# GpSimd compares the sources of layer 3; VectorE's compared row of that layer stands in PSUM

## Chip, cores and metric

The kernel runs on one core of a Trainium2 chip. The time is that of one execution on the device, in microseconds (us). TensorE multiplies matrices and writes to PSUM (eight banks); VectorE (DVE in the profile) and ScalarE (ACT) work element by element, GpSimd (POOL) too; SyncE (SP) issues transfers. All of them wait for each other by counting semaphores.

## What is computed

A graph of 12500 nodes with 32 features and 412500 edges (sorted by target) passes through four layers. Each layer adds something to `x` and normalises the rows:

```
x = ln(x + segment_sum(x[src], dst))                                  # layer 0
x = ln(x + gine(x, edge_attr))   # only the last of its five rounds counts; msg = relu(x[src] + edge_attr)
x = ln(x + segment_sum(x[dst] * edge_weight, src) @ weight)           # layer 2
gate = sigmoid(x[src] @ w_src + x[dst] @ w_tgt + bias)                # layer 3
norm = deg[src]**-0.5 * deg[dst]**-0.5                                # 0 where deg is 0
x = ln(x + segment_sum((norm * gate)[:, None] * x[src], dst))
```

## The kernel before, in words

**The sort stage.** The edges are cut into 52 chunks of 128 x 62. Each chunk's edges are sorted into a table of 128 rows by 98 columns of slots: the column of a slot is the low part of the source node, and what is kept per slot is the rest of the source's number (`lo`) and the target's distance from the chunk's first target (`dl`). GpSimd writes the edges' records to tables in DRAM with indirect transfers (line 645), 62 per chunk, each chunk behind two small copies (lines 641 and 642). It goes on with that while layers 0 and 1 run. VectorE makes the comparisons and ranks (lines 758 to 798).

**Gather and scatter by matmul.** A block is 14 of a chunk's 98 columns, so each layer's sweep has 52 x 7 = 364 blocks (layer 0 has its own, smaller blocks). A sweep is a loop of turns with 14 blocks each (two chunks), 25 times, and one more turn written out behind it: `sweep` at line 354. For each block a one-hot table is made, whose column for a slot has its one in the row of the slot's source, and TensorE multiplies it with the node features, which are split in three bf16 parts. That is the gather. The messages are split in three bf16 parts again, and a second one-hot table (of targets, 256 wide) as the moving operand adds them up in PSUM. That is the scatter.

**Layer 3** (`sum_gated`, which has a part on each engine, and `load_lo3` and `load_dl` on SyncE). Per block:
- SyncE fetches the row of `lo` (into `lo_bc3`) and the row of `dl` (into `dl_bc`), broadcast over 128 partitions, seven blocks ahead. It issues the next fetch into a buffer when the tables made from it are counted in `hot_t_made[3]` (line 566).
- VectorE makes three tables in `make_hots` (line 1043): `hot_t3` of the sources from `lo_bc3` (line 1046) and the two halves of `hot_td` of the targets from `dl_bc` (line 936). Each compares 1792 elements with the partition's number. There are two buffers, so VectorE first waits until TensorE has gathered the block two before (`gathered[3]`).
- TensorE's `gather` (line 1569) waits for the three, and for each of 14 column groups does three matmuls with `hot_t3` (line 1575) and two with `hot_td` (line 1578).
- VectorE adds up the logits (line 1055), ScalarE makes the gate of it (line 1320), VectorE multiplies the gathered features with it (`take`, line 1060), and ScalarE and VectorE split the product in three parts (lines 1325, 1077, 1335, 1087).
- VectorE makes the target table `hot_d3` (line 921) by comparing 14 numbers with a row of 1 to 256, each value held twice. In layers 0 and 1 that row is read from bank 5 of PSUM (`far_d`, copied there at lines 953 and 969), in layer 3 from `iota_d` in SBUF.
- TensorE's `sum_block` (line 1488) does the scatter: 14 matmuls of 256 columns.

**The order on VectorE** is written out by hand in the loop of lines 1072 to 1087: take of block b+1, left of b (line 1077), logits of b+2, the target table of b, the three tables of b+4, in the second block of each chunk the last chunk's sums are added to `agg3` (line 945), and the last part of the message of b (line 1087). On TensorE it is: gather of b+3, then the scatter of b. GpSimd has no work in layers 2 and 3; its program ends with a wait for the flag that chooses between this fast path and a general one.

## Time and profile before

| | us |
|---|---|
| Median of 3 runs | 8900.81 |
| Lowest and highest run | 8882.67, 9409.65 |
| Profiled execution | 8893.98 |
| Its span, first to last instruction | 8892.1 |

| Engine | busy us | share of the span |
|---|---|---|
| TensorE, matmul | 6226.5 | 70% |
| TensorE, weight load | 5789.8 | 65% |
| VectorE | 7434.3 | 84% |
| ScalarE | 2237.0 | 25% |
| GpSimd | 3358.3 | 38% |

The stages follow each other: the sort up to about 1380 us, layer 0 to 2450, layer 1 to 4800, layer 2 from 4870 to 6460, layer 3 from 6571 to 8755. The shares are means over them. For one stage the profile is asked for a window of time: busy time of each engine in it, the groups of its instructions, or the instructions one by one. A line of the source names a group; the profile leaves out the numbers of buffers, so `hot_t3` reads `hot_t` and `msg3` reads `msg_z`. Operations of VectorE overlap their neighbours a little, so the distance from start to start is shorter than a duration.

### The profile page before, as it was taken

Reading aid. Unit: us, or ns where it says so; the run is one execution under the profiler, and the core shown is the slowest. Engines: PE = TensorE matmul, PEld = TensorE weight load, DVE = VectorE, ACT = ScalarE, POOL = GpSimd, SP = SyncE. Lnnn points to the kernel's source line nnn. Section 1 sums busy time; section 2 is a strip of 40 time slices with the busy share of each in tenths; the row PEclk is TensorE's granted clock in tenths of the full one; section 3 lists DMA queues with packets and bytes.
Section 4 is the critical chain, followed back from the end, with each engine's and each line's share of the span. In section 5 each row is a group of like instructions: output and inputs, shape, how many; then the busy total and the mean of one; then the engine's idle time right before and its main releaser. Section 6 shows DMA issues by size and latency. Waiting matters only on the chain.

```text
span 8892.1 us, 285800 instructions
## 1 busy us (share of the span) xinstructions
PE 6226.5 (70%) x120824; PEld 5789.8 (65%) x120824; DVE 7434.3 (84%) x9535; ACT 2237.0 (25%) x5024; POOL 3358.3 (38%) x3346
## 2 busy tenths in 40 slices
PE   5777777998856666666666777777747777776774
PEld 4666666888845555555555777777746666666664
DVE  8999999999776666766675888888989999998994
ACT  2333333555312111211121222222211111111110
POOL 5777777777777777777600000000000000000000
PEclk8888888999867676766676898998967777778776
DMA  8991116777545555555431333333334444444451
GB/s 141 177 172 27 27 26 163 195 194 195 137 135 139 139 138 137 144 137 135 127 120 65 112 111 111 113 111 112 109 107 153 153 153 160 154 152 153 158 158 34
DMA packets 1018776, 1152.59 MB, mean 130 GB/s; under 512 B 569669, under 2 KB 764421, under 8 KB 1017351
## 3 DMA queue, kind: packets, MB, share of 16 engines
q1 hardware_dynamic: 716445, 656.04, 27.9%
q10 hardware_dynamic: 198120, 425.38, 17.0%
q0 software_dynamic: 103168, 54.68, 2.7%
q8 instruction: 970, 15.89, 0.7%
q14 instruction: 73, 0.60, 0.0%
HBM read 985.75 MB, written 149.95 MB: 128 GB/s over the span
## 4 chain that ended last, share of the span: by engine, by line
POOL 32%; DVE 31%; issue 21%; PE 8%; DMA 2%; DVEq 2%; SPq 2%; ACT 1%; ACTq 1%; POOLq 0%
POOL slot_table L645 31%; DVE hot_td L936 8%; DVE hot_d L921 7%; PE banks L1488 3%; DVE left L1016 2%; DVE left L1077 2%; DVE total L1060 2%; DMA slot_table<-recs,idx_now 2%; PE banks L1542 2%; DVE msg_z L1087 2%; DVE hot_t L1046 1%; PE banks L1426 1%; DVE hot_d L1033 1%; SPq L416 1%; DVE total L1003 1%
## 5 line engine op out<-in xcount | busy, mean ns | idle before, releaser
L645 POOL DMA_INDIRECT slot_table<-recs,idx_now x3224 | 3307.7, 1026 | 984.6 <-issue 953.2
L1488 PE MATMUL banks<-hot_d,msg 128*96 128x256 bf16 x10192 | 1706.0, 328 | 816.4 <-DVE msg L995 719.5
L1488 PEld LDWEIGHTS banks<-hot_d,msg 128*96 128x96 bf16 x10192 | 1380.4, 147 | 969.8 <-DVE msg L995 702.9
L921 DVE TENSOR_TENSOR hot_d<-lodl,banks 128x2560 bf16<-128x2560 bf16 (+1 forms) x884 | 1484.9, 1680 | 0.0
L1488 PE MATMUL banks<-hot_d,msg_z 128*96 128x256 bf16 x5096 | 905.4, 346 | 411.6 <-DVE msg_z L1087 411.4
L1488 PEld LDWEIGHTS banks<-hot_d,msg_z 128*96 128x96 bf16 x5096 | 752.1, 158 | 475.0 <-DVE msg_z L1087 408.8
L1542 PE MATMUL banks<-x_win,hot_td 128*128 128x32 bf16 x30576 | 846.6, 178 | 206.6 <-issue 192.9
L1542 PEld LDWEIGHTS banks<-x_win,hot_td 128*128 128x128 bf16 x30576 | 806.9, 97 | 219.7 <-issue 205.5
L936 DVE TENSOR_SCALAR hot_td<-dl_bc,part_col 128x1792 bf16<-128x1792 bf16 x1456 | 931.9, 684 | 15.3 <-DMA dl_bc<-row_table 15.3
L1575 PEld LDWEIGHTS banks<-parts,hot_t 128*128 128x128 bf16 x15288 | 707.7, 99 | 239.6 <-issue 212.1
L1575 PE MATMUL banks<-parts,hot_t 128*128 128x33 bf16 x15288 | 709.1, 182 | 214.0 <-issue 194.7
L921 DVE TENSOR_TENSOR hot_d<-lodl,iota_d 128x3584 bf16<-128x3584 bf16 x364 | 732.9, 2013 | 0.0
L995 DVE TENSOR_TENSOR msg<-left,msg 128x448 bf16<-128x448 f32 x364 | 228.4, 627 | 603.0 <-ACT msg L1300 603.0
L1578 PE MATMUL banks<-b_win,hot_td 128*128 128x3 bf16 x10192 | 684.4, 165 | 0.0
L1325 ACT CAST msg_z<-total 128x448 bf16<-128x448 f32 x364 | 210.0, 577 | 1751.5 <-PE banks L1488 1748.7
L1263 ACT CAST msg<-banks 128x480 bf16<-128x480 f32 (+1 forms) x1040 | 522.1, 554 | 503.4 <-PE banks L1488 468.1
L1578 PEld LDWEIGHTS banks<-b_win,hot_td 128*128 128x128 bf16 x10192 | 636.5, 99 | 0.0
L1401 PE MATMUL banks<-moved,hot_r 128*128 128x196 bf16 x3224 | 397.0, 299 | 322.2 <-DVEq L798 322.2
L1401 PEld LDWEIGHTS banks<-moved,hot_r 128*128 128x128 bf16 x3224 | 363.0, 118 | 351.8 <-DVEq L798 329.9
L1516 PEld LDWEIGHTS banks<-parts,hot_t 128*128 128x128 bf16 x15288 | 471.0, 102 | 160.9 <-issue 123.0
L1272 ACT ACTIVATE msg<-total 128x448 bf16<-128x448 f32 x364 | 209.9, 577 | 1427.4 <-PE banks L1488 1384.7
L1553 PE MATMUL banks<-msg_z,hot_d 128*128 128x32 bf16 (+1 forms) x15288 | 446.5, 179 | 168.2 <-DVE msg_z L1022 167.6
(186 smaller groups left out, 9650.8 us busy)
## 6 DMA issues: line engine op xcount, KB each, us to landing
dl_bc<-row_table SPq DMA_DIRECT2D x728, 448.0 KB, 4.6
lo_bc<-row_table ACTq DMA_DIRECT2D x364, 448.0 KB
lo_bc<-row_table SPq DMA_DIRECT2D x364, 448.0 KB
lo_bc<-row_table ACTq DMA_DIRECT2D x468, 320.0 KB
slot_table<-zeros SPq DMA_DIRECT2D x52, 1617.0 KB, 11.4
rec_in<-slot_table ACTq DMA_DIRECT2D x364, 231.0 KB, 3.5
slot_table<-recs,idx_now POOLq DMA_INDIRECT x3224
recs<-edge_attr SPq DMA_DIRECT2D x153, 256.0 KB
```

The source lines that it names most:

```text
L645: pool.indirect_dma_start(out=slot_dram[c.number], out_offset=bass.IndirectOffsetOnAxis(ap=idx_now[:, c.slot, g:g + 1], axis=0), in_=recs[ ...
L921: v.tensor_tensor(hot[:, blk.slot, 0:half], ids.unsqueeze(2).to_broadcast([P, half, WIN, 2]), steps.unsqueeze(1).to_broadcast([P, half, WI ...
L936: v.tensor_scalar(hot_td[:, blk.slot, k, :], dl_bc[:, blk.across], part_col[:, 1 + k:2 + k], None, ALU.is_equal).then_inc(hot_t_made[q], 1)
L995: v.tensor_tensor(part(2), left[:, blk.slot], part(1), ALU.subtract).then_inc(msg_made[1], 1)
L1263: s.copy(msg[:, blk.slot, 5 * j:5 * j + n, :].rearrange("p g f -> p (g f)"), banks[:, 2 * blk.slot + j, 0:3 * D * n]).then_inc(taken[0], 1)
L1401: mm = t.matmul(banks[:, 5, 0:2 * HB].rearrange("p (q h) -> p q h", q=2), group_of(hot_r, g), moved[:, :, g // 2, :, g % 2], start=(g == 0 ...
L1488: mm = t.matmul(banks[0:3 * D, 6 + blk.par, 0:WIN], rows[:, blk.slot, g, :], hot[:, blk.slot, g // 2, :, g % 2], start=(blk.b == 0 and g = ...
L1516: mm = t.matmul(banks[:, blk.slot, D * g:D * g + D], hot_t[:, blk.slot, slots_of(blk, g)], parts[:, blk.h0 + g, q, :], start=(q == 0), sto ...
L1542: mm = t.matmul(banks[:, 7, D * g:D * g + D], hot_td[:, blk.slot, k, slots_of(blk, g)], x_win[:, blk.par, k, q * D:(q + 1) * D], start=(k ...
L1553: mm = t.matmul(banks[:, blk.b, at:at + cols], hot_s[:, blk.slot, g // 2, :, g % 2], msg_z[:, blk.slot, g, first:end], start=False, stop=F ...
L1575: t.matmul(banks[:, blk.slot, at:at + YA], hot_t3[:, blk.slot, slots_of(blk, g)], parts3[:, blk.h0 + g, q, :], start=(q == 0), stop=(q == 2))
L1578: mm = t.matmul(banks[:, blk.slot, at + YA:at + 36], hot_td[:, blk.slot, k, slots_of(blk, g)], b_win[:, blk.par, k, 0:3], start=(k == 0), ...
```

## The change

`hot_t3` is made by GpSimd, in a loop of its own over the blocks (`make_near`), and counted in a new semaphore `near_made`. `hot_t_made[3]` counts two tables per block where it counted three. SyncE waits for each of the two ahead of the fetch that it concerns, and TensorE's gather waits for both. VectorE copies the row of 1 to 256 to bank 5 at the start of the layer, and `make_hot_d` reads it from there in each layer that calls it.

```diff
@@ SyncE, layer 3
                     if more >= BPC:
-                        sp.wait_ge(hot_t_made[3], 3 * blk.number + 3)
+                        sp.wait_ge(near_made, blk.number + 1)
                         load_lo3(blk.ahead(BPC))
+                        sp.wait_ge(hot_t_made[3], 2 * blk.number + 2)
                         load_dl(blk.ahead(BPC))
@@ GpSimd
+            def make_near(blk):
+
+                pool.wait_ge(lo_in[blk.b], 16 * blk.chunk + (16 + 32 * NCH))
+                wait_alone(pool, gathered[3], blk.number + 1)
+                pool.tensor_scalar(hot_t3[:, blk.slot, :], lo_bc3[:, blk.b, :], part_col[:, 0:1], None,
+                                   ALU.is_equal).then_inc(near_made, 1)
+
             def fast():
-                pool.wait_ge(flagged, 1)
+                pool.wait_ge(ready[2], 1)
+                for blk, more in sweep(pool):
+                    make_near(blk)
@@ VectorE, make_hot_d
-                steps = far_d if q < 2 else iota_d[:, :, :]
                 v.tensor_tensor(hot[:, blk.slot, 0:half], ids.unsqueeze(2).to_broadcast([P, half, WIN, 2]),
-                                steps.unsqueeze(1).to_broadcast([P, half, WIN, 2]), ALU.is_equal
+                                far_d.unsqueeze(1).to_broadcast([P, half, WIN, 2]), ALU.is_equal
                                 ).then_inc(hot_d_made[q], 1)
@@ VectorE, sum_gated
-                def make_hots(blk):
-                    dve.wait_ge(lo_in[blk.b], 16 * blk.chunk + (16 + 32 * NCH))
-                    dve.wait_ge(gathered[3], blk.number + 1)
-                    v.tensor_scalar(hot_t3[:, blk.slot, :], lo_bc3[:, blk.b, :], part_col[:, 0:1], None, ALU.is_equal
-                                    ).then_inc(hot_t_made[3], 1)
-                    make_hot_td(3, blk)
+                v.tensor_copy(banks[:, 5, 0:WIN], words_of(iota_d))
+                dve.drain()
...
                     if more >= 4:
-                        make_hots(blk.ahead(4))
+                        make_hot_td(3, blk.ahead(4))
@@ TensorE, gather of layer 3
-                    pe.wait_ge(hot_t_made[3], 3 * blk.number + 3)
+                    pe.wait_ge(hot_t_made[3], 2 * blk.number + 2)
+                    pe.wait_ge(near_made, blk.number + 1)
                     pe.wait_ge(chunk_in[1][blk.par], 16 * blk.turn + 16)
```

`wait_alone` waits and then counts up a semaphore that nobody waits for. The calls of `make_hots` ahead of the loop become `make_hot_td` in the same way.

## Rows read from the trace of the kernel before

**Rows 1.** Busy us (count) of PE, PEld, DVE, ACT, POOL; PEclk, DMA, GB/s: layer 3.
```profile
6571.00:8755.00 2184.00, 1564.39 (x30576) 1475.32 (x30576) 2007.08 (x2964) 421.73 (x1094) 0.00 (x0) 0.78 0.48 155
```

**Rows 2.** Groups of layer 3: busy us, mean ns | idle before, releaser.
```profile
L936 DVE TENSOR_SCALAR hot_td<-dl_bc,part_col 128x1792 bf16<-128x1792 bf16 x728 | 464.1, 679 | 2.4 <-DMA dl_bc<-row_table 2.4
L1046 DVE TENSOR_SCALAR hot_t<-lo_bc,part_col 128x1792 bf16<-128x1792 bf16 x364 | 247.2, 679 | 7.4 <-DMA lo_bc<-row_table 7.4
L1087 DVE TENSOR_TENSOR msg_z<-left,msg_z 128x448 bf16<-128x448 f32 x364 | 225.1, 619 | 0.9 <-ACT msg_z L1335 0.9
...
L1488 PE MATMUL banks<-hot_d,msg_z 128*96 128x256 bf16 x5096 | 905.4, 346 | 411.6 <-DVE msg_z L1087 411.4
```

**Rows 3.** Timeline of VectorE over two blocks: start us, us, operation.
```profile
7498.36 2.02 DVE L921 TENSOR_TENSOR hot_d<-lodl,iota_d 128x3584 bf16<-128x3584 bf16 x1
7500.29 0.68 DVE L1046 TENSOR_SCALAR hot_t<-lo_bc,part_col 128x1792 bf16<-128x1792 bf16 x1
7500.89 1.28 DVE L936 TENSOR_SCALAR hot_td<-dl_bc,part_col 128x1792 bf16<-128x1792 bf16 x2
7502.08 0.62 DVE L1087 TENSOR_TENSOR msg_z<-left,msg_z 128x448 bf16<-128x448 f32 x1
7502.61 0.62 DVE L1060 TENSOR_TENSOR total<-banks,gate 128x448 f32<-128x448 f32 x1
7503.15 0.62 DVE L1077 TENSOR_TENSOR left<-total,msg_z 128x448 f32<-128x448 f32 x1
7503.81 2.02 DVE L921 TENSOR_TENSOR hot_d<-lodl,iota_d 128x3584 bf16<-128x3584 bf16 x1
```

**Rows 4.** Waits of layer 3: who for whom, us in total, times, longest.
```profile
PE banks L1488 <- DVE msg_z L1087: 411.4, 338, 2.5
...
DVE logit L1055 <- PE banks L1578: 161.6, 24, 7.8
```

**Rows 5.** Timeline of TensorE: two scatters, with the idle time before.
```profile
7486.41 3.22 PE L1488 MATMUL banks<-hot_d,msg_z 128*96 128x256 bf16 x14 [0.29 <-DVE msg_z L1087]
...
7502.76 1.79 PE L1488 MATMUL banks<-hot_d,msg_z 128*96 128x256 bf16 x14 [0.48 <-DVE msg_z L1087]
```

**Rows 6.** Busy times around these two scatters; PEclk is the third number from the end.
```profile
7480.50:7490.00 9.50, 8.75 (x117) 8.12 (x118) 9.50 (x15) 1.43 (x4) 0.00 (x0) 0.50 0.58 191
...
7500.60:7507.00 6.40, 3.47 (x82) 3.11 (x77) 6.40 (x11) 2.30 (x6) 0.00 (x0) 1.00 1.04 310
```

**Rows 7.** Groups over the whole span: the target table's forms, the row's copy.
```profile
L921 DVE TENSOR_TENSOR hot_d<-lodl,iota_d 128x3584 bf16<-128x3584 bf16 x364 | 732.9, 2013 | 0.0
L921 DVE TENSOR_TENSOR hot_d<-lodl,banks 128x3584 bf16<-128x3584 bf16 x364 | 732.6, 2013 | 0.0
...
L969 DVE COPY banks<-iota_d 128x256 f32<-128x256 f32 x1 | 0.4, 428 | 0.3 <-issue 0.3
```

**Rows 8.** Groups of GpSimd over the whole span.
```profile
L625 POOL TENSOR_SCALAR_AFFINE_SELECT earlier<-earlier 128x7936 bf16<-128x7936 bf16 x1 | 7.2, 7246 | 0.0
L619 POOL MEMSET earlier<- 128x7936 bf16 x1 | 6.7, 6706 | 0.0
L631 POOL IOTA iota_d<- 128x512 bf16 x1 | 2.9, 2889 | 0.0
```

**Rows 9.** Timeline of VectorE and GpSimd where they meet, sort stage and layer 1.
```profile
248.48 1.75 DVE L776 TENSOR_TENSOR before<-before 128x3038 bf16<-128x3038 bf16 x1
248.55 1.83 POOL L642 COPY recs<-w_now 128x62 f32<-128x62 f32 x1
...
3155.01 2.01 DVE L921 TENSOR_TENSOR hot_d<-lodl,banks 128x3584 bf16<-128x3584 bf16 x1
3156.11 0.29 POOL L642 COPY recs<-w_now 128x62 f32<-128x62 f32 x1
...
4069.01 0.78 DVE L929 TENSOR_SCALAR hot_t<-lo_bc,part_col 128x1792 bf16<-128x1792 bf16 x1
4069.36 0.51 POOL L641 COPY idx_now<-idx 128x62 int32<-128x62 int32 x1
```

**Rows 10.** Source line 642: shortest, median and longest of GpSimd's second copy, ns.
```profile
L642 POOL COPY recs<-w_now x52: 285/292/1833, 81.4 to 4320.0; 128x62 f32<-128x62 f32 x52
```

More of the change, by code:

```diff
@@ L296, in build_program @@
         added = {q: sem(f"added{q}") for q in (0, 1, 3)}
+        near_made = sem("near_made")
         lo_in = [sem(f"lo_in{r}") for r in range(SBPC)]
@@ L1064, in sum_gated @@
                 first = Block(0, 0)
-                make_hots(first)
-                make_hots(first.ahead(1))
+                make_hot_td(3, first)
+                make_hot_td(3, first.ahead(1))
                 make_logits(first)
-                make_hots(first.ahead(2))
+                make_hot_td(3, first.ahead(2))
                 take(first)
                 make_logits(first.ahead(1))
-                make_hots(first.ahead(3))
+                make_hot_td(3, first.ahead(3))
                 for blk, more in sweep(dve):
```

## The prediction

> **What bounds the kernel now.** I read the stage of layer 3 first, because all that the change moves lies in it: 2184 us of the span of 8892.1. The row of busy time for that stretch [rows 1] shows VectorE at work for 2007.08 us (92%), TensorE for 1564.39 us (72%) at a mean granted clock of 0.78 (1.2 GHz for some 44% of the time, 2.4 GHz for the rest), and GpSimd for nothing. The groups of instructions [rows 2] show what VectorE does 364 times, once per block. The timeline of two successive blocks [rows 3] shows those operations head to tail: hot_d starts at 7498.36 and again at 7503.81, a period of 5.45 us with no gap. So VectorE sets the period, and each ns less on it is a ns less per block, until something else is late.
>
> Two things are late next [rows 4 to 6]. Once per turn of the loop (24 times in 26 turns) VectorE waits for the gather matmuls, 161.6 us in all, 6.7 us each [rows 4]. In that time TensorE waits for nothing that the profile shows; I take it for the start of its next loop body. TensorE itself waits for the finished messages 338 times, 411.4 us in all [rows 4], so it has slack on average. But with the clock at 1.2 GHz [rows 6] a block's scatter takes 3.22 us and TensorE waited only 0.29 us before it [rows 5]: there it needs 5.45 - 0.29 = 5.16 us per block.
>
> **What is removed.** The row table's compare (hot_t in layer 3, 679 ns) leaves VectorE. From its start to that of the next operation is 7500.89 - 7500.29 = 0.60 us [rows 3], since neighbours overlap. That is 364 x 0.60 = 218 us off the stage's path if nothing replaces it.
>
> **hot_d with its compared row in PSUM.** Costed at nothing: in layer 1 the same form (3584 elements, one operand in the banks) has a mean of 2013 ns, the layer 3 form with both operands in SBUF 2013 ns [rows 7]. The new copy of the row into PSUM is one instruction of 428 ns [rows 7] and a drain, once, under 1 us in all. The Trainium skill, page "VectorE: DVE Perf Modes", section on the perf-mode tier table, says that a two-tensor operation drops from 2x to 1x with any PSUM operand. By that rule hot_d would cost about 2 us more in each block, some 700 us in all; the trace disagrees, with two rows of equal 2013 ns, and the measurement decides.
>
> **The compare on GpSimd: its length.** The trace has no tensor_scalar there. The nearest row is affine_select, which also reads a bf16 row, compares and writes bf16: 7936 elements in 7246 ns, 0.913 ns each [rows 8]. For 1792 elements that is 1.64 us. Of the ends, memset (6706 ns for 7936 elements) gives 1.51 us and iota (2889 ns for 512, 5.64 ns each) 10.1 us; both only write, so I take 1.64 us. GpSimd is then busy a third of the period.
>
> **The compare on GpSimd: its place.** It starts when gather(b-2) has ended, and gather(b) needs it about two periods later minus one gather (2 x 4.85 - 1.8 = 7.9 us), so TensorE doesn't wait for it. Nor does SyncE's queue: it now waits for GpSimd ahead of load_lo3, with load_dl and the following block's loads behind it, but that compare is done before hot_td, and loads run seven blocks ahead. In GpSimd's queue nothing stands behind it but the next compare.
>
> **The compare on GpSimd: what it does to VectorE.** This term decides the sign. The sort stage and layer 1 show the two engines blocking each other [rows 9]. A GpSimd copy of 62 elements, 292 ns at the median [rows 10], took 1.83 us when it started 0.07 us after a VectorE operation with two SBUF inputs (1.75 us, from 248.48): it ended just behind it. Another took 0.51 us, to 4069.87, beside a hot_t of layer 1 that ended at 4069.79, and that hot_t, the form of hot_t and hot_td here, took 0.78 us against 679 ns [rows 2]: GpSimd's descriptor writing and copy held it up too. A copy beside a hot_d whose row lies in PSUM took 0.29 us, the median. So exclusive with GpSimd are, in each block, left and msg (two SBUF inputs) and the two hot_td; total, logits and the new hot_d read PSUM and are not.
>
> Now the phase. Put zero at the end of msg (7502.70) and take the starts from [rows 3]; hot_td follows hot_d where hot_t stood. After the change left stands at 0.45 to 1.07, hot_d at 1.11 to 3.13, hot_td at 3.04 to 4.32, msg at 4.23 to 4.85. Scatter runs from 0.06; the gather behind it lasts (1564.39 - 905.4) / 364 = 1.81 us [rows 1, 2]. At 2.4 GHz [rows 6] the scatter takes 1.79 us [rows 5], the gather ends at 3.7, and GpSimd asks in the middle of hot_td. If it is let in at the end of hot_td, msg waits until 4.32 + 1.64 = 5.96 (1.7 us late); if only behind msg, the next left waits until 6.49 in place of 5.30 (1.2 us late). At 1.2 GHz the gather ends at 5.2, just ahead of the next left: either left waits until 6.84 (1.5 us late), or GpSimd comes after left and hides under logits and hot_d (0 us). The hole under hot_d is long enough for 1.64 us, but GpSimd asks at the wrong time. I take the middle of each pair: 0.56 x 1.45 + 0.44 x 0.75 = 1.14 us of new waiting per block.
>
> The Trainium skill, page "SBUF — State Buffer", section "Who interferes with whom", speaks against this change: a GpSimd instruction and a VectorE one in a two-port mode or (for GpSimd reads) with two SBUF inputs hold a shared port pair exclusively, for the whole instruction, and the second waits. The trace agrees as far as the 1.83 us and 0.78 us go; it shows no long GpSimd operation beside hot_td.
>
> **Sum.** Per block -0.60 + 1.14 = +0.54 us; x 364 = +197 us. At each back edge the wait for gather shrinks by what the block before it has grown, 24 x 0.54 = -13 us. Net +184 us. The profiled execution took 8893.98 us (span 8892.1), 0.1% under the median of the runs, 8900.81; 8894 + 184 = 9078, say 9080. With the ends of both pairs the waiting is 0.67 to 1.61 us, the net per block +0.07 to +1.01, and the time 8920 to 9245: this case's own range. What a measurement can tell from no change is about 2%, 178 us, so 8723 and 9079 are the borders.
>
> **Rivals.**
> - Hidden: GpSimd delays nobody, since it is served between VectorE's operations or bars them only briefly. For it: the 0.78 us of hot_t are only 0.10 us over its usual 679 ns. Against it: what ran on GpSimd then moved only 62 elements. The period falls to 4.85 us at 2.4 GHz, but at 1.2 GHz TensorE's 5.16 us becomes the bound, a gain of 0.29: 0.56 x 0.60 + 0.44 x 0.29 = 0.46 us per block, -169 us, and +11 at the back edges, where VectorE comes earlier and waits longer: 8736. If gathers made ahead carry TensorE over the slow stretches it is 218 - 14 = 204: 8690. It decides once the new waiting is under the 0.60 us per block that the removal gives. Chance 27%; over 2% faster in a third of it.
> - GpSimd is slow at this operation, between the two rows. At twice affine_select's rate, 3.3 us, the exposed part grows by about 1.64 us in each block, net +2.18 us, 364 x 2.18 - 24 x 2.18 = +741 us: 9635; at 1.5 times, +462 us: 9356. It decides from the point where the operation is longer than the 2.0 us between the end of left and hot_td. Nothing in the trace speaks for it but iota. Chance 16%.
> - GpSimd becomes the bound: at iota's 10.1 us the period is that, +4.65 x 364 = +1.7 ms: 10590. Chance 3%.
> - Nothing moves, because the compare was hidden: excluded by the gapless timeline, except in the waits at the back edges. Chance 2%.
>
> **Numbers.** Forecast case 52%: a third of it inside 2% (under 9079, where the late start under hot_d is common), two thirds above. Faster by over 2%: 0.27 x 1/3 = 0.09, say 0.10. Within 2%: 0.17 + 0.18 + 0.02 = 0.37, say 0.36. Slower: 0.35 + 0.16 + 0.03 = 0.54. The range takes in the hidden case's end and the start of the slow case: 8690 to 9430. That leaves out the slow GpSimd from some 1.6 times affine_select's duration on, and the 10 us case, about 15%.
>
> **What would show it.** In the changed kernel's layer 3: a GpSimd tensor_scalar x364, mean near 1.7 us when it starts under hot_d and above 2 us when it starts under hot_td; hot_td, msg or left longer than before (679 and 619 ns for the first two), or gaps ahead of them that no wait explains; hot_d still 2013 ns; a period of hot_d starts near 6.0 us, varying with TensorE's clock; VectorE's wait for logits a little under 6.7 us at the back edges; TensorE at a higher mean clock or with more waiting. The prediction is wrong if hot_td, msg and left keep their durations and the period is near 4.85 to 5.16 us, or if the GpSimd operation is not near 1.64 us.

## The result

The changed kernel takes 9874.3 us (median of 10 runs, 9811.7 to 9895.89) against 8891.25 us (median of 10), a ratio of 1.110 with a 95% interval of 1.107 to 1.113: slower by 983 us. One of the ten runs before, 9409.65 us, fell in a slower state of the chip and is left out of the ratio. The forecast was 9080 us with a range of 8690 to 9430. The direction was right, the size was not, and the time lies far outside the range.

The profiled execution has a span of 9849.0 us, 956.9 us more than before. The busy times by window show where. The columns are the window, then busy us (and count) of PE, PEld, DVE, ACT and POOL, then the granted clock, the DMA share and GB/s. The first row is layers 0 to 2 of the changed kernel, the second its layer 3.

```profile
1377.00:6545.00 5168.00, 3675.04 (x77043) 3426.63 (x77043) 4148.17 (x5643) 1380.15 (x2940) 2323.96 (x2344) 0.81 0.48 132
6545.00:9712.00 3167.00, 1625.21 (x30577) 1530.91 (x30577) 3023.49 (x2602) 438.62 (x1094) 1751.24 (x364) 0.68 0.33 107
```

Layers 0 to 2 are as before (VectorE is busy in them for 4148.17 us, and was for 4147.34), and so is the end behind layer 3 (137 us in both). Layer 3 has grown from 2184 us [rows 1] to 3167 us (the windows are cut a little differently, which is some 25 us of it). VectorE is busy in it for 3023.49 us where it was 2007.08, with 364 operations fewer. GpSimd has 1751.24 us, 4.8 us per block. TensorE does the same work, with much more waiting, at a mean granted clock of 0.68 in place of 0.78.

The groups of instructions of that window answer to [rows 2], and give VectorE's loss by operation (busy us, mean ns | idle before, releaser):

```profile
L946 DVE TENSOR_SCALAR hot_td<-dl_bc,part_col 128x1792 bf16<-128x1792 bf16 x728 | 1193.1, 1679 | 8.3 <-DMA dl_bc<-row_table 8.3
L931 DVE TENSOR_TENSOR hot_d<-lodl,banks 128x3584 bf16<-128x3584 bf16 x364 | 730.2, 2006 | 0.0
L1082 DVE TENSOR_TENSOR left<-total,msg_z 128x448 f32<-128x448 f32 x364 | 713.3, 1960 | 0.0
L1092 DVE TENSOR_TENSOR msg_z<-left,msg_z 128x448 bf16<-128x448 f32 x364 | 226.0, 621 | 19.7 <-ACT msg_z L1340 1.3
```

hot_td has grown from 464.1 to 1193.1 us and left (223.1 us before) to 713.3 us. hot_d and msg are as before, and so is total (223.8 us). A held operation shows no idle time before it: the profile books the wait as its duration. So the engine looks busier (86% of the span after, 84% before), although it does less.

GpSimd's own instruction stands in the page so:

```profile
L667 POOL TENSOR_SCALAR hot_t<-lo_bc,part_col 128x1792 bf16<-128x1792 bf16 x364 | 1751.2, 4816 | 3548.2 <-DMA lo_bc<-row_table 2159.8
```

The timelines of both engines over two blocks (start us, us, operation) answer to [rows 3] and show how it happens:

```profile
8002.99 2.01 DVE L931 TENSOR_TENSOR hot_d<-lodl,banks 128x3584 bf16<-128x3584 bf16 x1
8004.92 1.27 DVE L946 TENSOR_SCALAR hot_td<-dl_bc,part_col 128x1792 bf16<-128x1792 bf16 x2
8006.33 0.63 DVE L1092 TENSOR_TENSOR msg_z<-left,msg_z 128x448 bf16<-128x448 f32 x1
8006.87 0.62 DVE L1065 TENSOR_TENSOR total<-banks,gate 128x448 f32<-128x448 f32 x1
8007.40 3.87 DVE L1082 TENSOR_TENSOR left<-total,msg_z 128x448 f32<-128x448 f32 x1
8011.19 0.20 DVE L1060 TENSOR_REDUCE logit<-banks 128x14 f32<-128x56 f32 x1
8011.32 2.00 DVE L931 TENSOR_TENSOR hot_d<-lodl,banks 128x3584 bf16<-128x3584 bf16 x1
8013.25 4.70 DVE L946 TENSOR_SCALAR hot_td<-dl_bc,part_col 128x1792 bf16<-128x1792 bf16 x2
```
```profile
8007.30 9.58 POOL L667 TENSOR_SCALAR hot_t<-lo_bc,part_col 128x1792 bf16<-128x1792 bf16 x2 [7.02 <-PE banks L1584]
```

GpSimd waited for a gather ahead of only 197 of its 364 compares in this layer; here two gathers have ended, and it runs two compares back to back, 4.79 us each, from 8007.30 to 16.88. left starts 0.10 us behind the first and takes 3.87 us in place of 0.61, so it was let in 3.36 us after GpSimd's start, 1.43 us before its end. hot_d passes untouched beside the second. hot_td takes 4.70 us for its two halves in place of 1.27: it was let in 0.2 us before the second compare's end. The instructions of the layer, taken one by one, show the same: each of the 364 compares held exactly one operation of VectorE. In 180 cases it was the first half of hot_td (3.35 us each on average), in 28 the second half (4.5 us), in 156 left (3.15 us), and never msg. In layer 3 the waits of VectorE for the gather are shorter than before (104.3 us, against 161.6 in [rows 4]), and the waits of TensorE for the messages stand at 1386.1 us:

```profile
PE banks L1493 <- DVE msg_z L1092: 1386.1, 209, 8.4
...
DVE logit L1060 <- PE banks L1584: 104.3, 25, 5.4
```

TensorE has no wait for GpSimd in the stage. SyncE's queue has: ahead of load_lo3 it waits for the compare 128 times. In the kernel before, its queue waited in the same place for VectorE's tables (251 times, 1102.6 us).

```profile
SPq L519 <- POOL hot_t L667: 671.3, 128, 11.4
```

Nobody is late by it, since the loads run seven blocks ahead: in the layer the only wait for a row is the 8.3 us of hot_td, once, and GpSimd's for its very first row.

### The profile page after: what moved, and what is told of

It reads as the page before. It is cut to its first block, busy times and chain, and to the rows that moved or that the text cites. A ratio compares the mean times of both kernels' runs of the same rounds, so it can differ in the third digit from the quotient of the medians.

```text
span 9849.0 us, 286815 instructions
## 1 busy us (share of the span) xinstructions
PE 6270.5 (64%) x120824; PEld 5830.8 (59%) x120824; DVE 8450.4 (86%) x9172; ACT 2253.7 (23%) x5024; POOL 5101.4 (52%) x3710
## 4 chain that ended last, share of the span: by engine, by line
DVE 31%; POOL 25%; issue 19%; PE 13%; DVEq 3%; ACT 3%; ACTq 2%; DMA 2%; SPq 1%; POOLq 0%
POOL slot_table L647 25%; DVE hot_td L946 12%; PE banks L1493 10%; DVE left L1082 6%; DVEq L953 2%; DVE hot_d L931 2%; DVE left L1026 2%; DVE msg_z L1092 1%; PE banks L1547 1%; DVE msg L1005 1%; DMA slot_table<-recs,idx_now 1%; ACT msg L1305 1%; ACTq L1249 1%; PE banks L1431 1%; DVE hot_d L1043 1%
## 5 line engine op out<-in xcount | busy, mean ns | idle before, releaser
L667 POOL TENSOR_SCALAR hot_t<-lo_bc,part_col 128x1792 bf16<-128x1792 bf16 x364 | 1751.2, 4816 | 3548.2 <-DMA lo_bc<-row_table 2159.8
L931 DVE TENSOR_TENSOR hot_d<-lodl,banks 128x3584 bf16<-128x3584 bf16 (+1 forms) x1248 | 2215.2, 1775 | 0.8 <-PE banks L1493 0.7
L1493 PE MATMUL banks<-hot_d,msg_z 128*96 128x256 bf16 x5096 | 964.2, 361 | 1389.1 <-DVE msg_z L1092 1386.1
L946 DVE TENSOR_SCALAR hot_td<-dl_bc,part_col 128x1792 bf16<-128x1792 bf16 x1456 | 1660.9, 1184 | 21.3 <-DMA dl_bc<-row_table 21.3
L1493 PEld LDWEIGHTS banks<-hot_d,msg_z 128*96 128x96 bf16 x5096 | 796.6, 166 | 1454.7 <-DVE msg_z L1092 1210.7
L1082 DVE TENSOR_TENSOR left<-total,msg_z 128x448 f32<-128x448 f32 x364 | 713.3, 1960 | 0.0
```

Source lines behind the costliest of these rows:

```text
L667: pool.tensor_scalar(hot_t3[:, blk.slot, :], lo_bc3[:, blk.b, :], part_col[:, 0:1], None, ALU.is_equal).then_inc(near_made, 1)
L931: v.tensor_tensor(hot[:, blk.slot, 0:half], ids.unsqueeze(2).to_broadcast([P, half, WIN, 2]), far_d.unsqueeze(1).to_broadcast([P, half, WI ...
L946: v.tensor_scalar(hot_td[:, blk.slot, k, :], dl_bc[:, blk.across], part_col[:, 1 + k:2 + k], None, ALU.is_equal).then_inc(hot_t_made[q], 1)
L1082: v.tensor_tensor(left3[:, blk.slot], total3[:, blk.slot], part(0), ALU.subtract).then_inc(rest_made[3], 1)
L1493: mm = t.matmul(banks[0:3 * D, 6 + blk.par, 0:WIN], rows[:, blk.slot, g, :], hot[:, blk.slot, g // 2, :, g % 2], start=(blk.b == 0 and g = ...
```

## The experiments

The theory: GpSimd's compare bars VectorE's hot_td and left, and it is three times as long as the forecast took it. The rivals: the row in PSUM costs; TensorE or SyncE waits for GpSimd's table and is late by it; it is contention that makes the compare long. The kernel before ran on the same chip as each group of runs: 8873.8 us beside e1 to e4, 8866.8 beside e5 to e8, 8879.0 beside e9 to e12. e1, e11 and e12 were run 10, 7 and 5 times, the others once; what is read from those rests mainly on the durations in the profile of that same run.

**e1: the PSUM row alone.** In the kernel before:

```diff
-                steps = far_d if q < 2 else iota_d[:, :, :]
...
-                                steps.unsqueeze(1).to_broadcast([P, half, WIN, 2]), ALU.is_equal
+                                far_d.unsqueeze(1).to_broadcast([P, half, WIN, 2]), ALU.is_equal
...
                 start_sweep(3)
+                v.tensor_copy(banks[:, 5, 0:WIN], words_of(iota_d))
+                dve.drain()
```

> The kernel before, with one part of the change: hot_d of layer 3 compares with the row in PSUM, VectorE still makes hot_t, GpSimd does nothing in layer 3. Theory (barring: the loss comes from GpSimd's 4.8 us compare keeping VectorE's left and hot_td out): same time as before, 8870 to 8915 us, hot_d 2013 ns. Rival (the PSUM row is what costs): hot_d longer than 2013 ns or a stage of layer 3 longer than 2184 us, so up to some hundred us slower.

Measured: 8873.5 us, ratio 0.9998 (0.9987 to 1.0009); hot_d 2007 ns. By itself the row in PSUM costs nothing and gives nothing. All of the loss belongs to the other part.

**e2: the row in SBUF again, GpSimd's compare kept.** In the changed kernel:

```diff
-                                far_d.unsqueeze(1).to_broadcast([P, half, WIN, 2]), ALU.is_equal
+                                (far_d if q < 2 else iota_d[:, :, :]).unsqueeze(1).to_broadcast([P, half, WIN, 2]), ALU.is_equal
```

> The changed kernel with the other part undone: GpSimd makes hot_t, but hot_d compares with the row in SBUF again, so it has two SBUF inputs. Theory of barring: hot_d is then one of the operations that wait until GpSimd has read its input (3.36 us after its start, as left does); at present GpSimd's 4.8 us start under hot_d often and cost nothing there, so hot_d shows delays of up to 3.4 us and the time goes above the 9850 of the changed kernel, by 50 to 700 us. Rival (only one-input operations in the fast form and left are held, or the PSUM row has no use): 9850 +- 30.

Measured: 10060 us, 186 us more than the median of the changed kernel (the spans of the two profiles differ by 210 us), so the PSUM row is worth some 200 us once GpSimd works beside it. The sign was right, the path was not: hot_d itself kept its duration. Groups of the layer in this kernel, and GpSimd's instruction (shortest, median and longest, ns):

```profile
L946 DVE TENSOR_SCALAR hot_td<-dl_bc,part_col 128x1792 bf16<-128x1792 bf16 x728 | 1404.5, 1969 | 8.4 <-DMA dl_bc<-row_table 8.4
L931 DVE TENSOR_TENSOR hot_d<-lodl,iota_d 128x3584 bf16<-128x3584 bf16 x364 | 731.3, 2009 | 0.0
```
```profile
L667 POOL TENSOR_SCALAR hot_t<-lo_bc,part_col x364: 4797/5144/6646, 6551.5 to 9895.3; 128x1792 bf16<-128x1792 bf16 x182
```

hot_d came first, and GpSimd was held behind it: its longest instruction is 1.85 us over its shortest, about a hot_d. Those us came back at hot_td, whose sum rose by 211 us over the changed kernel. Barring works in both directions: the engine that comes second is held, and the hold is booked as its duration.

**e3: GpSimd's compare without a user.** In the kernel before with e1's edit, VectorE makes all of its tables, and GpSimd compares 1664 elements per block in a spare tile:

```diff
-                pool.wait_ge(flagged, 1)
+                pool.wait_ge(ready[2], 1)
+                pool.memset(spare[:, :], 0.0).then_inc(spared, 1)
+                for blk, more in sweep(pool):
+                    wait_alone(pool, gathered[3], blk.number + 1)
+                    wait_alone(pool, spared, blk.number + 1)
+                    pool.tensor_scalar(spare[:, :], spare[:, :], part_col[:, 0:1], None, ALU.is_equal
+                                       ).then_inc(spared, 1)
```

> The kernel before with the row in PSUM, and GpSimd compares 1664 elements per block in a spare tile that nobody reads, started by the same signal (gathered). VectorE makes all of its tables. Nobody waits for GpSimd by a semaphore. Theory of barring: GpSimd's operation takes 1664/1792 of 4.8, about 4.45 us; hot_t, hot_td and left wait for it as before, 2.7 to 3.5 us per block, so 9850 to 10150 us. Rival (the loss comes from TensorE or SyncE waiting for GpSimd's table): the time of before, 8890 +- 60.

Measured: 9902 us. Nobody waits for this table by a semaphore, and the kernel is 1028 us slower than before. Groups of the layer:

```profile
L1055 DVE TENSOR_SCALAR hot_t<-lo_bc,part_col 128x1792 bf16<-128x1792 bf16 x364 | 774.4, 2128 | 6.5 <-DMA lo_bc<-row_table 6.5
L943 DVE TENSOR_SCALAR hot_td<-dl_bc,part_col 128x1792 bf16<-128x1792 bf16 x728 | 659.4, 945 | 0.0
L1086 DVE TENSOR_TENSOR left<-total,msg_z 128x448 f32<-128x448 f32 x364 | 602.2, 1654 | 0.0
```

hot_t has grown by 527 us over [rows 2], hot_td by 195, left by 379: 1101 us. The loss is contention of the two engines, and the rival of TensorE or SyncE being late falls.

**e4: GpSimd's forms by themselves.** The kernel before, with eleven forms behind its last result, three times each, while VectorE is idle; the first of them:

```diff
-                pool.wait_ge(flagged, 1)
+                pool.wait_ge(ready[3], 1)
+                tried = 0
+                for _ in range(3):
+                    pool.tensor_scalar(hot_t3[:, 0, :], lo_bc3[:, 0, :], part_col[:, 0:1], None, ALU.is_equal).then_inc(spared, 1)
+                    tried += 1
+                    pool.wait_ge(spared, tried)
...
```

> The kernel before, and after its last result GpSimd runs eleven forms of an operation three times each with VectorE idle: is_equal against the partition's number for 1792, 896 and 448 bf16 elements, against a constant, mult and subtract in its place, f32 in place of bf16, a copy, a two-input subtract. It shows what makes the compare 4.8 us. Theory A (the compare's own rate, no waiting in it): 1792 take 4.8 us alone, 448 about 1.3 us, and some other form (copy, mult or f32) is near affine_select's 0.91 ns per element. Theory B (contention with VectorE is what makes it long): alone it takes near 1.64 us. The total is that of before plus what the forms add, 60 to 150 us.

Measured: the groups of GpSimd (L666, L670, L674: is_equal against the partition's number for 1792, 896 and 448 elements; L678 against a constant; L694 mult of f32; L698 a copy; L702 two inputs, subtract):

```profile
L666 POOL TENSOR_SCALAR hot_t<-lo_bc,part_col 128x1792 bf16<-128x1792 bf16 x3 | 14.4, 4802 | 4412.5 <-DVEq L959 4412.3
L694 POOL TENSOR_SCALAR agg<-agg,part_col 128x1792 f32<-128x1792 f32 x3 | 14.4, 4799 | 0.3
...
L678 POOL TENSOR_SCALAR hot_t<-lo_bc 128x1792 bf16<-128x1792 bf16 x3 | 14.2, 4717 | 0.3
L702 POOL TENSOR_TENSOR hot_t<-lo_bc 128x1792 bf16<-128x1792 bf16 x3 | 10.7, 3562 | 0.2
L670 POOL TENSOR_SCALAR hot_t<-lo_bc,part_col 128x896 bf16<-128x896 bf16 x3 | 7.6, 2520 | 0.3
...
L698 POOL COPY hot_t<-lo_bc 128x1792 bf16<-128x1792 bf16 x3 | 5.0, 1679 | 0.2
L674 POOL TENSOR_SCALAR hot_t<-lo_bc,part_col 128x448 bf16<-128x448 bf16 x3 | 4.2, 1400 | 0.3
```

Theory A holds. Alone, the compare takes 4802 ns. From 448 to 1792 elements it grows by 3402 ns, 2.53 ns per element, over a fixed 0.27 us. The operation (compare, mult or subtract) and the type (bf16 or f32) make no difference, and a constant in place of the column takes only 0.08 us off (4717 ns). A copy of the same elements takes 1679 ns. The row that the prediction took, affine_select [rows 8], is near the copy, not near tensor_scalar, and even the two-input form is faster. The Trainium skill, page "GPSIMD Engine Reference", section "Engine selection", calls one-input operations roughly line-rate on GpSimd. That fits the copy here (0.94 ns per element) and not tensor_scalar, which took 2.9 times as long as the copy.

**e5: the compare in four pieces.** In the changed kernel:

```diff
-                pool.tensor_scalar(hot_t3[:, blk.slot, :], lo_bc3[:, blk.b, :], part_col[:, 0:1], None,
-                                   ALU.is_equal).then_inc(near_made, 1)
+                for k in range(4):
+                    piece = slice(448 * k, 448 * k + 448)
+                    pool.tensor_scalar(hot_t3[:, blk.slot, piece], lo_bc3[:, blk.b, piece], part_col[:, 0:1], None,
+                                       ALU.is_equal).then_inc(near_made, 1)
```

(TensorE and SyncE wait for four counts per block.)

> The changed kernel with GpSimd's compare cut in four instructions of 448 elements (1.40 us each when alone, 1.5 us from start to start). Theory (one instruction bars VectorE until its own reads or writes are done, then VectorE gets in): no left or hot_td is held for more than about 1.4 us at a time although GpSimd's sum of work grows from 4.8 to 5.9 us; about 9150 to 9550 us in place of 9850. Rival (VectorE is held until GpSimd's whole queue is idle, or the loss is GpSimd's total time): 9850 us or more, with holds of 3 to 5 us.

Measured: 9057 us, below the expected 9150 to 9550. The same compare, with 31% more time on GpSimd (2289.0 us against 1751.2), is 818 us faster than the changed kernel:

```profile
L948 DVE TENSOR_SCALAR hot_td<-dl_bc,part_col 128x1792 bf16<-128x1792 bf16 x728 | 613.1, 882 | 9.3 <-DMA dl_bc<-row_table 9.3
L1084 DVE TENSOR_TENSOR left<-total,msg_z 128x448 f32<-128x448 f32 x364 | 260.8, 716 | 0.0
L1094 DVE TENSOR_TENSOR msg_z<-left,msg_z 128x448 bf16<-128x448 f32 x364 | 240.0, 659 | 44.5 <-ACT msg_z L1342 42.5
```
```profile
L669 POOL TENSOR_SCALAR hot_t<-lo_bc,part_col 128x448 bf16<-128x448 bf16 x1456 | 2289.0, 1590 | 2199.9 <-DMA lo_bc<-row_table 2143.5 <-PE banks L1586 56.5
```
```profile
PE banks L1583 <- POOL hot_t L669: 561.3, 296, 12.7
```

So an instruction is the unit of barring, and VectorE gets in between two. The holding has shrunk from 1219 us to 149 (hot_td) + 38 (left) + 15 (msg). What bounds now is GpSimd: 2289.0 us busy, 6.3 us per block, and TensorE waits for it.

**e6: GpSimd placed by VectorE's queue.** In the changed kernel GpSimd also waits for a count that VectorE's queue adds behind the logits:

```diff
+                wait_alone(pool, placed, blk.number + 1)
...
+                dve.sem_inc(placed, 2)
...
                     v.tensor_reduce(logit[:, blk.slot, :], found(blk)[:, :, D:36], X, ALU.add
                                     ).then_inc(logits_made, 1)
+                    dve.sem_inc(placed, 1)
```

> The changed kernel, but GpSimd also waits until VectorE has come past the logits of the block two before, so that its compare starts with hot_d (a semaphore that VectorE's queue counts up behind the logits). Theory (it is the place of the 4.8 us that costs): left is never held, hot_td is held until 4.6 us after GpSimd's start in each block, of which hot_d covers 2.0: period about 4.85 + 2.6 = 7.45 us in place of 8.6, so 9400 to 9450 us. Rival (place plays no part): 9850 +- 60.

Measured: 9880 us, but the edit did not do what it was meant to, so it decides nothing on place. The queue adds the count when it has passed the instruction on, ahead of the engine. In the timeline GpSimd, released by VectorE's queue (DVEq), started at 8002.00, while the logits behind which the count stands ran only from 8002.54:

```profile
8002.54 0.21 DVE L1063 TENSOR_REDUCE logit<-banks 128x14 f32<-128x56 f32 x1
```
```profile
8002.00 5.29 POOL L669 TENSOR_SCALAR hot_t<-lo_bc,part_col 128x1792 bf16<-128x1792 bf16 x1 [6.52 <-DVEq L1065]
```

At 8009.00 it started again, and left, from 8009.94, took 3.38 us. In the layer left was held less than in the changed kernel (530.6 - 223.1 = 308 us) and hot_td more (1389.0 - 464.1 = 925 us), 1233 us together where it was 1219.

**e7: left with one SBUF input.** In the changed kernel total of layer 3 is kept in PSUM banks 2 and 3:

```diff
+        total_ps = lambda blk: banks[:, 2 + blk.slot, 0:BG * D].rearrange("p (g f) -> p g f", f=D)
...
-                    v.tensor_tensor(left3[:, blk.slot], total3[:, blk.slot], part(0), ALU.subtract
+                    v.tensor_tensor(left3[:, blk.slot], total_ps(blk), part(0), ALU.subtract
...
```

> The changed kernel with the gated rows (total of layer 3) in PSUM banks 2 and 3, so that left has one SBUF input only. Theory (left is held because both of its inputs lie in SBUF): left keeps 0.61 us, its 490 us of holding go, hot_td alone is held; as GpSimd now finds the port free from the end of hot_td to the next hot_td (3.6 us of its 4.6), it holds it 1 to 2 us per block: period 5.9 to 6.9, 8870 to 9240 us. Rival (left is held for another reason, by being next): left's holding stays and the time is 9850 +- 60.

Measured: 9790 us, where 8870 to 9240 were expected. left is free of holding, as the theory says (490 us less), and hot_td takes most of that over (415 us more):

```profile
L947 DVE TENSOR_SCALAR hot_td<-dl_bc,part_col 128x1792 bf16<-128x1792 bf16 x728 | 1607.8, 2248 | 8.6 <-DMA dl_bc<-row_table 8.6
...
L1083 DVE TENSOR_TENSOR left<-banks,msg_z 128x448 f32<-128x448 f32 x364 | 222.0, 610 | 0.0
```

So two SBUF inputs are the reason why left is held. The expected time missed, since it counted one compare per block in an even rhythm. The timeline has them in pairs:

```profile
7997.93 7.74 DVE L947 TENSOR_SCALAR hot_td<-dl_bc,part_col 128x1792 bf16<-128x1792 bf16 x2
```
```profile
7995.27 9.92 POOL L667 TENSOR_SCALAR hot_t<-lo_bc,part_col 128x1792 bf16<-128x1792 bf16 x2 [6.42 <-PE banks L1585]
```

hot_td's two halves took 7.74 us, one half behind each compare. Why the compares come in pairs is argued and not shown: while VectorE is held TensorE gets no message, and the next gather, which would start GpSimd, comes when VectorE runs again.

**e9: GpSimd placed by the finished logits.** As e6, but GpSimd waits for `logits_made`, which the logits add when they are done:

```diff
+                wait_alone(pool, logits_made, blk.number + 1)
...
+                dve.sem_inc(logits_made, 2)
...
-                    act.wait_ge(logits_made, blk.number + 1)
+                    act.wait_ge(logits_made, blk.number + 3)
```

> As the run before that tried to place GpSimd's compare, but it now waits until the logits of the block two before are finished, not until VectorE's queue has passed them (there it started at or ahead of left and held it). Theory of place: GpSimd starts 0.1 us into hot_d, left is never held, hot_td is held until 4.6 us after the start, less the 1.9 us that are left of hot_d: 2.7 us per block and no more, period 7.5 to 7.7 us, 9400 to 9500 us. Rival (whatever its start, 4.8 us cost the same): 9850 +- 60.

Measured: 9603 us, 271 us faster than the changed kernel. Two timelines, VectorE and GpSimd:

```profile
8003.85 0.61 DVE L1084 TENSOR_TENSOR left<-total,msg_z 128x448 f32<-128x448 f32 x1
...
8004.50 2.00 DVE L932 TENSOR_TENSOR hot_d<-lodl,banks 128x3584 bf16<-128x3584 bf16 x1
8006.43 4.21 DVE L947 TENSOR_SCALAR hot_td<-dl_bc,part_col 128x1792 bf16<-128x1792 bf16 x2
```
```profile
8004.78 4.79 POOL L668 TENSOR_SCALAR hot_t<-lo_bc,part_col 128x1792 bf16<-128x1792 bf16 x1 [3.00 <-DVE logit L1062]
```

left is never held, and hot_td is held for 4.21 - 1.27 = 2.94 us here and about as long in nearly every block, until 4.59 us after GpSimd's start. The next hot_d starts at 8012.30, a period of 7.80 us where 7.5 to 7.7 were expected: GpSimd started 0.28 us into hot_d, not 0.1. The time lies 103 us above the expected 9500, and the period explains at least 36 us of that (0.10 x 364). The rest I put down to the expectation having set a period between back edges against a mean over the stage, which holds the waits there too. Place matters, and 4.8 us don't fit in the hole under hot_d.

**e10: a copy of the predicted length.** In the changed kernel, GpSimd copies in place of comparing, so the kernel leaves out the comparison and the table of sources is not one-hot:

```diff
-                pool.tensor_scalar(hot_t3[:, blk.slot, :], lo_bc3[:, blk.b, :], part_col[:, 0:1], None,
-                                   ALU.is_equal).then_inc(near_made, 1)
+                pool.tensor_copy(hot_t3[:, blk.slot, :], lo_bc3[:, blk.b, :]).then_inc(near_made, 1)
```

> The changed kernel with GpSimd's compare replaced by a copy of the same 1792 elements (so the table of sources is not one-hot and the output is not the reference's): 1.68 us in place of 4.80, everything else alike. It is the case that the prediction took for the compare itself (1.64 us). If only the duration was wrong in the prediction: 8920 to 9245 us, with holds of about 1.1 us per block. If the holding was wrong as well (each operation of VectorE is held much longer or shorter than GpSimd's own span): outside this, near 8740 where nothing is held.

Measured: 9023 us, 144 us over the kernel before on that chip, where the prediction had +184 and +25 to +350 as bounds. Groups of the layer:

```profile
L945 DVE TENSOR_SCALAR hot_td<-dl_bc,part_col 128x1792 bf16<-128x1792 bf16 x728 | 608.8, 876 | 10.9 <-DMA dl_bc<-row_table 10.9
L1081 DVE TENSOR_TENSOR left<-total,msg_z 128x448 f32<-128x448 f32 x364 | 459.1, 1261 | 0.0
```
```profile
L667 POOL COPY hot_t<-lo_bc 128x1792 bf16<-128x1792 bf16 x364 | 613.8, 1686 | 3827.7 <-DMA lo_bc<-row_table 2115.4 <-PE banks L1583 1712.3
```

The holding is (608.8 - 464.1) + (459.1 - 223.1) = 381 us, 1.05 us per block, against 1.14 in the prediction. It falls on other operations than the prediction had: in the trace left is held in 180 blocks (1.3 us each), the first half of hot_td in 155 (0.9 us), msg in 4, and 25 copies hold nobody.

**e11: a compare that fits in the hole.** e9's wait, GpSimd compares the first 448 elements, VectorE the other 1344:

```diff
+                pool.tensor_scalar(hot_t3[:, blk.slot, 0:448], lo_bc3[:, blk.b, 0:448], part_col[:, 0:1], None,
+                                   ALU.is_equal).then_inc(near_made, 1)
...
+                    v.tensor_scalar(hot_t3[:, blk.slot, 448:BG * P], lo_bc3[:, blk.b, 448:BG * P], part_col[:, 0:1],
+                                    None, ALU.is_equal).then_inc(hot_t_made[3], 1)
```

> GpSimd compares 448 of the 1792 elements, starting when the logits are finished, VectorE the other 1344. Theory of place and length: 1.40 us fit under the 1.9 us of hot_d, so nothing is held and VectorE saves 448 elements at 3.84 per ns, 0.12 us per block: 43 us faster than before at most, 8825 to 8850 for 8870. Rival (any GpSimd operation costs VectorE something, or SyncE and TensorE wait for it): 8870 to 8950.

Measured: 8841.8 us (median of 7), ratio 0.9954 (0.9938 to 0.9970), 37 us faster than before, of 43 that were to be had: under 2%, but clear of the noise.

```profile
L947 DVE TENSOR_SCALAR hot_td<-dl_bc,part_col 128x1792 bf16<-128x1792 bf16 x728 | 464.3, 678 | 2.7 <-DMA dl_bc<-row_table 2.7
...
L1091 DVE TENSOR_TENSOR left<-total,msg_z 128x448 f32<-128x448 f32 x364 | 222.4, 611 | 0.0
L1060 DVE TENSOR_SCALAR hot_t<-lo_bc,part_col 128x1344 bf16<-128x1344 bf16 x364 | 203.8, 560 | 6.6 <-DMA lo_bc<-row_table 6.6
```

hot_td and left stand at their sums of before (464.1 and 223.1). A GpSimd operation of 1.40 us, started under an operation of 2.0 us that it doesn't contend with, cost VectorE nothing here.

**e8 and e12: the same work on ScalarE.** Both are the same kernel, in which GpSimd does nothing in layer 3, VectorE makes no hot_t, and ScalarE makes it behind the gate:

```diff
...
+                    s.activation(hot_t3[:, blk.slot, 0:14 * P], lo_bc3[:, blk.b, 0:14 * P], ACT.Abs, bias=part_col[:, 0:1],
+                                 scale=-1.0).then_inc(folded, 1)
+                    act.wait_ge(folded, blk.number + 1)
+                    s.activation(hot_t3[:, blk.slot, 0:14 * P], hot_t3[:, blk.slot, 0:14 * P], ACT.Relu, bias=ones[:, 0:1],
+                                 scale=-1.0).then_inc(near_made, 1)
```

> GpSimd does nothing in layer 3 and VectorE makes no hot_t; ScalarE makes it in two passes, |p - lo| and relu(1 - that), 1792 elements each, behind the gate. It shows what the removal from VectorE is worth without GpSimd. Theory: VectorE's period falls to 4.85 us where TensorE keeps up and to 5.16 at 1.2 GHz, so 8690 to 8740 us. Rival: ScalarE (1.2 us of work per block now, some 3.4 more, over 4.6 in all) comes late with the first part of the messages, and the time is 8800 to 9100 us.

> The kernel in which ScalarE makes the table of sources in two passes, again, now timed in rounds: it came out at 8713 us against 8867. Expected: 0.980 to 0.985 of the time before, which is what 0.60 us per block less at 2.4 GHz and 0.29 at 1.2 GHz give (158 us).

Measured: 8713 us (e8, one run) and 8688.5 us (e12, median of 5), ratio 0.9788 (0.9772 to 0.9805), 191 us faster than before and a little better than expected. This version beats both kernels. Its layer 3 by window, ScalarE's two passes, VectorE's operations that GpSimd had held, and TensorE's wait for the table:

```profile
6571.00:8576.00 2005.00, 1536.41 (x30502) 1407.64 (x30499) 1796.91 (x2596) 1654.28 (x1818) 0.00 (x0) 0.82 0.53 167
```
```profile
L1321 ACT ACTIVATE hot_t<-hot_t,ones 128x1792 bf16<-128x1792 bf16 x362 | 647.4, 1788 | 11.8
L1318 ACT ACTIVATE hot_t<-lo_bc,part_col 128x1792 bf16<-128x1792 bf16 x362 | 642.0, 1773 | 0.0
```
```profile
L938 DVE TENSOR_SCALAR hot_td<-dl_bc,part_col 128x1792 bf16<-128x1792 bf16 x724 | 462.0, 680 | 2.7 <-DMA dl_bc<-row_table 2.7
...
L1074 DVE TENSOR_TENSOR left<-total,msg_z 128x448 f32<-128x448 f32 x364 | 223.9, 615 | 0.0
```
```profile
PE banks L1588 <- ACT hot_t L1321: 252.6, 196, 9.9
```

ScalarE spends 3.56 us per block on what took VectorE 0.68, and is busy 83% of the stage. It holds up no operation of VectorE: hot_td has a mean of 680 ns and left of 615, as before. TensorE's gather does wait for the table, 252.6 us in all, but VectorE's own waits for the gather grow only from 161.6 us [rows 4] to 177.4. The layer takes 179 us less. So most of the 218 us that the change takes off VectorE were to be had, and the place they were moved to lost them.

## Why the prediction was wrong

The direction was forecast, the size was missed by the length of one instruction, and the size of the holding was near for a path that was in part another one.

**The bound, the removal, the PSUM row.** Right. VectorE sets the period; removing hot_t is worth 179 us of the stage with a helper that holds up nothing on VectorE (e12), inside the 158 to 204 that the rival "hidden" had worked out; the row in PSUM costs nothing (e1). What the prediction left out is what it is good for: with GpSimd at work it saves some 200 us (e2). With two SBUF inputs hot_d holds up GpSimd, and GpSimd then holds hot_td that much longer.

**The compare's length.** This is the step that failed. The prediction took 1.64 us from affine_select's rate [rows 8]; it measured 4.80 us, alone as well as in the kernel (e4). affine_select and the copy run near 0.93 ns per element, a tensor_scalar at 2.53 and a fixed 0.27 us. The row was near in what it does (reads bf16, compares, writes bf16) and far in how it is carried out. The rival with a slow GpSimd stopped at twice affine_select's duration (its text says rate), gave 9635 us for it and had 16%, and the range left most of it out; the two rows that it stood between, 0.91 and 5.64 ns per element, did hold 2.53. The range should have reached to where a third or half of that span leads.

**Barring, and its price.** Right in kind, and near in size for the length that it was given. With a copy of 1.68 us the holding is 1.05 us per block against 1.14, and the time +144 us against +184 (e10). Part of that nearness is luck. The prediction let GpSimd in at the end of hot_td, with msg or the next left to pay, and put nothing at hot_td itself; in e10 the first half of hot_td paid in 155 blocks and msg in 4. The upper end of the case's own range also comes out of its terms as 8894 + 340 x 1.01 = 9237 us, not 9245, which changes nothing. At 4.80 us it is (1193.1 - 464.1 + 713.3 - 223.1) / 364 = 3.35 us per block. The sum in the prediction's form is then -218 + 1219 - 57 (shorter waits for the gather) = +944 us; the two spans differ by 956.9. The prediction's rule for a longer compare, one us more of waiting for each us of length, would have given 4.30 us per block: it left out that left is let in 1.43 us before the compare's end, which is worth 156 x 1.43 / 364 = 0.61 us per block, and that a compare that starts under hot_d is covered for as long as hot_d still runs.

**Who is held.** left (156 times) and hot_td (208 times), which the prediction had among those that cannot run beside GpSimd. msg never: its sum had grown by only 0.9 us (226.0 against 225.1). What the prediction's phase had wrong is that GpSimd would wait for the end of hot_td. hot_td is two instructions, and GpSimd starts ahead of the first, mostly under hot_d, or between the two (28 times). At left it comes in while total, which reads PSUM, is running.

**What was said to wait for nothing.** Right for TensorE, which had no wait for GpSimd in the changed kernel; in e5, where GpSimd's work grew to 6.3 us per block, it had. For SyncE's queue it was wrong in the letter and right in the effect: it waited for GpSimd 671.3 us in all, and no load that anybody waited for came late by it.

**Signs named ahead.** A period near 6.0 us was wrong (8.6 on average); longer hot_td and left, an unchanged hot_d and shorter waits for logits came true (4.2 us each in place of 6.7). TensorE was to show a higher mean clock or more waiting: it waits more, and its clock fell to 0.68. The profile shows the lower clock together with longer waits of TensorE; what in them makes the chip grant less was not tried.

## What to carry to other kernels

Before work is moved to GpSimd, time the very instruction there, alone and in its size: here two that look alike in the profile, affine_select and the compare, differ by 2.9 times per element. Then look at what VectorE does in the meantime. In these runs operations with two SBUF inputs and the fast one-input bf16 form waited for the whole of a GpSimd instruction or for most of it, and the profile booked that as their duration. What helped was an instruction of GpSimd that fits under one that reads PSUM and is started by a completed instruction just ahead of that (e11), and a long one cut into pieces (e5). A slower engine that holds up nothing on VectorE (here ScalarE, at five times VectorE's duration) can be the better helper.

## What the runs showed of the hardware

- GpSimd's tensor_scalar: 0.27 us and 2.53 ns per element of 128 partitions, the same for is_equal, mult and subtract, bf16 and f32; a copy takes 1679 ns and a two-input subtract 3562 ns for 1792 elements (e4).
- The two sides of barring end at different times. hot_td, the fast one-input form, is let in 0.2 us before GpSimd's instruction ends, in all 208 cases of the changed kernel; left, with two SBUF inputs, 1.43 us before the end of a 4.80 us compare (3.36 us after its start, in all 156 cases) and 0.13 us before the end of a copy (e10: left from 8009.29 took 2.02 us beside a copy from 8009.15 to 10.83). The Trainium skill, page "SBUF — State Buffer", section "SBUF: two separate sides", says that the one that starts first gets the shared port pair for the whole instruction. The trace agrees for hot_td to 0.2 us; left is held for less than that, and the measurement decides. That left waits for GpSimd's reads alone, which end earlier than its writes, would fit it, but is argued and not shown.
- A semaphore that VectorE's queue counts up behind an instruction comes before that instruction has run: in e6 GpSimd started 0.54 us ahead of the logits behind which the count stood. One that the instruction itself counts up comes after it: in e9 GpSimd started at 8004.78, 0.20 us behind the end of the logits (8004.38 to 8004.58).
